# A two-layer recurrent block on one Trainium2 core: the 16 state products of a channel tile added in groups of four on GpSimd and then on TensorE, one bank for the up products instead of two, and the state rows stored in another order

## The chip, the core and the metric

The kernel runs on one core of a Trainium2 chip. The core has TensorE (PE, matrix products into eight PSUM banks), VectorE (DVE), ScalarE (ACT), GpSimd (POOL) and SyncE (SP), which issues most DMAs. The engines run their own instruction queues and wait for each other by semaphores alone. The metric is the device time of one execution in microseconds; lower is better.

## The reference, cut to what matters

Two layers over an input of 8 sequences x 256 tokens x 128 channels. Each layer normalises x, runs a selective state-space recurrence (`s`) and an expert network (`g`) on the result, and adds their product:

```
xn = _layernorm(x)
s = _L1_attn_ref(xn, ...)          # recurrence, 16 states for each channel
g = _silu(_L1_ffn_ref(xn, ...))    # 8 experts of 512 hidden units, each weighed per token
x = x + s * g
```

The parts of the second layer that matter here, for each sequence:

```
s = s * dA + (d_t * u_t)[..., None] * B_t[:, :, None, :]     # the state, 16 numbers a channel
y_t = jnp.einsum('bhdn,bhn->bhd', s, C_t)                    # the sum over the 16 states
h = jax.nn.silu(g) * u                                       # hidden units: gate and up product
expert_out = jnp.einsum('ebsf,efh->ebsh', h, w_down)
```

The second layer has 256 inner channels, so two tiles (m = 0, 1) of 128 partitions, and 16 states each: 32 recurrences, called chunks (c = 0 to 31), for every pair of sequences.

## The kernel before

The 8 sequences are worked on as 4 pairs of 512 tokens each; a tile is 128 partitions x 512 tokens in f32. The first layer runs over the four pairs, then the second layer does. The second layer's work on a pair (a pass) is cut into 32 slots (`UNITS`). In each slot every engine has a hand-written list of steps, and the order of the slots sets the order in each queue.

A slot of the second layer holds one unit u of the expert network and one chunk c of the recurrence:

- TensorE: for every unit three products for the gate (L1698 to L1700, in two banks in turn), the down product L1794 of unit u-3, and the up product L1784 of unit u-1. The gate products of four units stand together in the slots 3 and 0 of every four. Some slots also hold head products of the next pair (L1560, L1647, L1676 and others).
- ScalarE: the silu of the gate (L1472) for four units at a time, the decays (L1409) of the recurrence for four to five chunks, and the functions of the next pair's head.
- VectorE: the scan L841 of a chunk, the hidden product L955 (silu of the gate times the up product, read from its bank) of unit u-2, and the drive L834 of the next chunk, which reads half of the CB tile.
- GpSimd: for every chunk the product of state and C row (L1145 for the first of 16, L1149 for the rest, into `addend`), and the addition L1151 of `addend` to the running sum `product[:, m, :]`. All 15 additions of a tile are made here. GpSimd also weighs the tokens for each expert (L1208, into xw).
- SyncE: the loads of the rows B and C of each chunk, spread over 64 partitions each, into CB, a ring of four slots (`ROWS`). A load waits until GpSimd has read the chunk four before. The rows come from the DRAM tensor crow, laid out as state, kind (C or B), tokens.

When the 16 chunks of a tile are done, VectorE adds the kept input to the sum (`finish_y`, L961), and after the second tile TensorE multiplies with the output weights (L1837). This uses bank 0 (`Y_BANK`), in the first slots of the next pass.

The up products have two banks: `up_bank(u)` gives bank 5 for units below 6 and for odd units, and bank 0 (the `Y_BANK`, which the pass's end needs only for the output) for the even units from 6 on. So from unit 7 on an up product waits for the hidden product of the unit two before it (`up_before`):

```python
pe.wait_ge(hid_ready.sem, hid_ready.at1(i, up_before(u) + 1))
```

## Time and profile before

| | |
|---|---|
| Median of 3 runs | 751.04 us (750.94 to 751.63) |
| The profiled execution | 750.94 us |
| Its span in the trace | 748.8 us |
| Busy: PE, DVE, POOL, ACT | 593.4, 574.0, 546.9, 461.1 us |
| L1151 POOL (the additions) | 120 times, 1301 ns each |
| L1149 POOL (the products) | 120 times, 1279 ns each |
| L841 DVE (the scan) | 128 times, 1218 ns each |

The first layer fills the first 292 us or so; the four passes of the second layer follow. An engine's busy time is averaged over stages that have different limits, so the table says little by itself: the passes are to be read one by one. An f32 product of 128x512 shows as two records on PE, and records overlap, since products are pipelined. "Idle" in brackets at a row's end is the time in which the engine had nothing to do before it, with the instruction that ended the idle time.

### The profile page before, as it was taken

The numbers are of one execution on the slowest core, as the hardware profiler recorded it, in microseconds if no ns is written. First come the engines' busy times: TensorE is split into PE (matmuls) and PEld (weight loads), VectorE is DVE, ScalarE is ACT, GpSimd is POOL, SyncE is SP. The second block draws the span as 40 slices with busy tenths as digits, with TensorE's granted clock in tenths as the row PEclk, the third lists the DMA queues.
The fourth block names the chain that finished last, engine by engine and source line by source line (L and its number), as shares of the span: only waits on it lengthen the run. The fifth ranks groups of instructions, "written<-read, shape, count | busy, mean of one in ns | idle before, by whom it ended". The sixth has DMA issues, their size and how long they took to land. (4 is left out here: it accounts for less than half of the span.)

```text
span 748.8 us, 8019 instructions
## 1 busy us (share of the span) xinstructions
PE 593.4 (79%) x1910; PEld 321.6 (43%) x1910; DVE 574.0 (77%) x899; ACT 461.1 (62%) x724; POOL 546.9 (73%) x443
## 2 busy tenths in 40 slices
PE   4546999799437865898977899978899988887884
PEld 2211667576203323454443554444454444443432
DVE  6586678767668836988768988876988786888974
ACT  5844465765524357865687756776766775866450
POOL 2378646535566624899887799896799797699995
PEclk9557799999756985999999999999999998999998
DMA  8355977987587527587765677765567755676760
GB/s 258 120 182 190 334 262 263 353 318 211 159 262 249 148 64 178 157 198 183 187 172 145 161 196 195 173 183 141 153 185 195 186 154 155 155 197 174 218 168 17
DMA packets 71214, 142.22 MB, mean 190 GB/s; under 512 B 8352, under 2 KB 37088, under 8 KB 71168
## 3 DMA queue, kind: packets, MB, share of 16 engines
q1 hardware_dynamic: 67984, 130.74, 62.3%
q0 software_dynamic: 3184, 10.98, 4.2%
q8 instruction: 15, 0.25, 0.1%
q14 instruction: 31, 0.25, 0.1%
HBM read 133.23 MB, written 8.45 MB: 189 GB/s over the span
## 5 line engine op out<-in xcount | busy, mean ns | idle before, releaser
L1149 POOL TENSOR_TENSOR product<-state,CB 128x512 f32<-128x512 f32 x120 | 153.5, 1279 | 43.3 <-DVE state L841 38.5
L1151 POOL TENSOR_TENSOR product<-product 128x512 f32<-128x512 f32 x120 | 156.1, 1301 | 9.4
L841 DVE TENSOR_TENSOR_SCAN state<-decay,bank 128x512 f32<-128x512 f32 x128 | 155.9, 1218 | 8.3 <-POOL product L1149 0.4
L1784 PE MATMUL bank<-xw,wu 128*128 128x512 f32 x256 | 136.7, 618 | 17.0 <-DVE hid L955 17.0
L1794 PE MATMUL bank<-hid,wd 128*128 128x512 f32 x256 | 135.4, 612 | 12.5 <-DVE hid L955 12.5
L1472 ACT ACTIVATE sg<-bank 128x512 f32<-128x512 f32 x128 | 75.5, 597 | 88.8 <-PE bank L1700 80.0
L955 DVE TENSOR_TENSOR hid<-sg,bank 128x512 f32<-128x512 f32 x128 | 85.2, 666 | 46.2 <-PE bank L1784 44.6
L1708 PE MATMUL bank<-product,early 128*128 128x512 f32 x128 | 81.5, 734 | 46.4 <-POOL product L1163 46.4
L834 DVE TENSOR_TENSOR bank<-bank,CB 128x512 f32<-128x512 f32 x128 | 88.9, 695 | 17.2 <-DMA CB<-crow 15.5
L1698 PE MATMUL bank<-XH,wh 128*128 128x512 f32 x128 | 76.0, 594 | 23.0 <-ACT sg L1472 15.1
L1163 POOL TENSOR_TENSOR product<-state,CB 128x512 f32<-128x512 f32 x44 | 58.0, 1326 | 36.6 <-DVE state L827 30.7
L1409 ACT ACTIVATE decay<-delta,negA 128x510 f32<-128x510 f32 x128 | 82.2, 709 | 4.1 <-DVE delta L807 3.6
L1784 PEld LDWEIGHTS bank<-xw,wu 128*128 128x128 f32 x256 | 48.1, 194 | 83.3 <-issue 58.2
L827 DVE TENSOR_TENSOR_SCAN state<-decay,bank 128x512 f32<-128x512 f32 x64 | 78.0, 1219 | 4.4
L1794 PEld LDWEIGHTS bank<-hid,wd 128*128 128x128 f32 x256 | 47.6, 194 | 55.1 <-issue 31.2
L1708 PEld LDWEIGHTS bank<-product,early 128*128 128x128 f32 x128 | 25.1, 224 | 75.8 <-POOL product L1163 53.1
L1417 ACT ACTIVATE decay<-delta,negA 128x510 f32<-128x510 f32 x64 | 44.4, 713 | 14.5 <-DVE state L827 14.5
L1699 PE MATMUL bank<-XL,wh 128*128 128x512 f32 x128 | 53.3, 416 | 0.0
L1700 PE MATMUL bank<-XH,wl 128*128 128x512 f32 x128 | 53.1, 415 | 0.0
L1698 PEld LDWEIGHTS bank<-XH,wh 128*128 128x128 f32 x128 | 25.7, 201 | 52.8 <-ACT sg L1472 25.8
L1208 POOL TENSOR_TENSOR xw<-XR,cwb 128x512 f32<-128x512 f32 x32 | 42.9, 1342 | 6.1 <-DMA cwb<-cwrow 3.0
L1409 ACT ACT_TABLE_LOAD x32 | 41.1, 1283 | 0.6
(213 smaller groups left out, 960.4 us busy)
## 6 DMA issues: line engine op xcount, KB each, us to landing
CB<-crow SPq DMA_DIRECT2D x256, 256.0 KB, 4.1
CB<-crow SPq DMA_DIRECT2D x44, 512.0 KB, 5.0
cwb<-cwrow SPq DMA_DIRECT2D x32, 256.0 KB, 4.4
szm<-crow SPq DMA_DIRECT2D x11, 512.0 KB, 5.2
cwb<-crow SPq DMA_DIRECT2D x9, 512.0 KB, 5.6
xw<-Wg_dram SPq DMA_DIRECT2D x8, 256.0 KB, 6.4
wu<-Wu_dram SPq DMA_DIRECT2D x8, 256.0 KB, 7.4
wd<-Wd_dram SPq DMA_DIRECT2D x8, 256.0 KB, 6.7
```

The costliest lines, as they stand in the source:

```text
L827: v.tensor_tensor_scan(state[:, g % RING, :], place0(g), drive, 0.0, ALU.mult, ALU.add).then_inc(state_ready.sem, 1)
L834: v.tensor_tensor(drive, dx, CB[:, c % ROWS, 1, :], ALU.mult).then_inc(drive_ready.sem, 1)
L841: v.tensor_tensor_scan(state[:, c % RING, :], decay[:, PLACE[c], :], drive, 0.0, ALU.mult, ALU.add).then_inc(state_ready.sem, 1)
L955: v.tensor_tensor(hid[:, u % 2, :], sg[:, PLACE[u], :], bank[up_bank(u)][:, :], ALU.mult).then_inc(hid_ready.sem, 1)
L1149: p.tensor_tensor(addend, state[:, c % RING, :], cs, ALU.mult).then_inc(state_used.sem, 1)
L1151: ins = p.tensor_tensor(product[:, m, :], product[:, m, :], addend, ALU.add)
L1409: a.activation(by_batch(decay[:, PLACE[c], :])[:, :, 1:], by_batch(delta[:, m, :])[:, :, 1:], ACT.Exp, scale=negA[:, c:c + 1]).then_inc(de ...
L1472: a.activation(sg[:, PLACE[u], :], bank[stream_bank(u)][:, :], ACT.Silu).then_inc(silu_ready.sem, 1)
L1698: t.matmul(dst, wh[:, e, ws], XH[:, :], start=True, stop=False)
L1708: t.matmul(bank[Y_BANK][:, :], ident[:, :], product[:, g % RING_Y, :], start=(c == 0), stop=(c == N - 1)).then_inc(summed.sem, 1)
L1784: t.matmul(bank[up_bank(u)][:, :], wu[:, e, 128 * f:128 * f + 128], xw[:, e % 2, :], start=True, stop=True).then_inc(up_ps.sem, 1)
L1794: ins = t.matmul(bank[OUT_BANK][:, :], wd[:, u, :], hid[:, u % 2, :], start=(u == 0), stop=(u == UNITS - 1))
```

## The change

It has three parts, all of which touch the second layer, the third one both layers.

1. The running sum on GpSimd is cut into groups of four chunks (`PAIR`, `ENTRIES`: eight groups a pass). The first chunk of a group is multiplied straight into `product[:, e % 2, :]`, the other three are multiplied and added. The four groups of a tile are then summed on TensorE by a product with the identity into bank 0 (`sum_entry`), and `finish_y` reads that bank. GpSimd waits for the sum two groups back (`summed`) before it writes a product tile again. The slots of the eight sums are `SUMS1`: 7, 11, 14, 18, 22, 26, 30, and slot 2 of the next pass (34).
2. Bank 0 is taken by these sums, so all up products share bank 5, and each waits for the hidden product of the unit just before it.
3. crow is laid out as kind, state, tokens. A CB load then reads two runs of 512 numbers for a partition and not one run of 1024.

```diff
+PAIR = 4
+ENTRIES = C1 // PAIR
+SUMS1 = [max(CHUNKS1[PAIR * e + PAIR - 1] + SUM_LAG1, LATE + 1) for e in range(ENTRIES)]
...
-                src = crow[(g // N) % 2, 0, g % N:g % N + 1, :, :].rearrange("n k t -> n (k t)")
-                sp.dma_start(cb_pair(g).rearrange("p k t -> p (k t)"), src.to_broadcast((128, 2 * T))).then_inc(cb0_in[CB_OF[g]].sem, 16)
+                src = crow[(g // N) % 2, 0:1, :, g % N, :]
+                sp.dma_start(cb_pair(g), src.to_broadcast((128, 2, T))).then_inc(cb0_in[CB_OF[g]].sem, 16)
...
-                    src = crow[j % 2, m, N * h + n:N * h + n + 1, :, :].rearrange("n k t -> n (k t)")
-                    dst = CB[64 * h:64 * h + 64, c % ROWS, :, :].rearrange("p k t -> p (k t)")
-                    sp.dma_start(dst, src.to_broadcast((64, 2 * T))).then_inc(cb_in[c % ROWS].sem, 16)
+                    src = crow[j % 2, m:m + 1, :, N * h + n, :]
+                    sp.dma_start(CB[64 * h:64 * h + 64, c % ROWS, :, :], src.to_broadcast((64, 2, T))).then_inc(cb_in[c % ROWS].sem, 16)
...
-                v.tensor_tensor(hid[:, u % 2, :], sg[:, PLACE[u], :], bank[up_bank(u)][:, :], ALU.mult).then_inc(hid_ready.sem, 1)
+                v.tensor_tensor(hid[:, u % 2, :], sg[:, PLACE[u], :], bank[UP_BANK][:, :], ALU.mult).then_inc(hid_ready.sem, 1)
...
-                dve.wait_ge(group_ready.sem, group_ready.at1(i, m + 1))
+                dve.wait_ge(summed.sem, summed.at1(i, (m + 1) * N // PAIR))
...
-                v.tensor_tensor(yT[:, m, :], xd[:, m, :], product[:, m, :], ALU.add).then_inc(yT_ready.sem, 1)
+                v.tensor_tensor(yT[:, m, :], xd[:, m, :], bank[Y_BANK][:, :], ALU.add).then_inc(yT_ready.sem, 1)
...
+                e = c // PAIR
...
+                if c % PAIR == 0:
+
+                    pool.wait_ge(summed.sem, at(summed, max(e - PRODS + 1, 0)))
+                    p.tensor_tensor(product[:, e % PRODS, :], state[:, c % RING, :], cs, ALU.mult).then_inc(state_used.sem, 1)
...
-                    pool.wait_ge(group_ready.sem, at(group_ready, m))
+                    pool.wait_ge(group_ready.sem, at(group_ready, e))
...
+            def sum_entry(i, e):
+                if e == 0:
+
+                    pe.wait_ge(s_read.sem, s_read.at1(i, 0))
+                    pe.wait_ge(gated.sem, gated.at1(i, 0))
+                if e == N // PAIR:
+                    pe.wait_ge(yT_ready.sem, yT_ready.at1(i, 1))
+                pe.wait_ge(group_ready.sem, group_ready.at1(i, e + 1))
+                k = e % (N // PAIR)
+                t.matmul(bank[Y_BANK][:, :], ident[:, :], product[:, e % PRODS, :], start=(k == 0), stop=(k == N // PAIR - 1)).then_inc(summed.sem, 1)
...
-                t.matmul(bank[up_bank(u)][:, :], wu[:, e, 128 * f:128 * f + 128], xw[:, e % 2, :], start=True, stop=True).then_inc(up_ps.sem, 1)
+                pe.wait_ge(hid_ready.sem, hid_ready.at1(i, u))
+                t.matmul(bank[UP_BANK][:, :], wu[:, e, 128 * f:128 * f + 128], xw[:, e % 2, :], start=True, stop=True).then_inc(up_ps.sem, 1)
...
+                for e in now(SUMS1, u):
+                    sum_entry(i, e)
...
-    crow = nc.dram_tensor("crow", (2, J1, 2 * N, 2, T), F32, kind="Internal").ap()
+    crow = nc.dram_tensor("crow", (2, J1, 2, 2 * N, T), F32, kind="Internal").ap()
```

What stands in the queues changes at the places that follow. On TensorE, slots 12 to 14 of the first pass, before: the up products of units 11, 12 and 13 (`bank<-xw,wu`), the down products (`bank1<-hid,wd`), and the next pair's head products (`bank7`, `bank3`).

```order
L1784 MATMUL bank5<-xw,wu 128x512
L1794 MATMUL bank1<-hid,wd 128x512
L1784 MATMUL bank0<-xw,wu 128x512
L1560 MATMUL bank7<-xs,later 96x512
L1647 MATMUL bank3<-XNP,w_cv 128x512 x2
L1794 MATMUL bank1<-hid,wd 128x512
L1784 MATMUL bank5<-xw,wu 128x512
L1647 MATMUL bank3<-XNP,w_cv 128x512
L1647 MATMUL bank3<-XNP,later 128x512
```

The same place now (the line numbers of the changed kernel are smaller by 8 to 13):

```order
L1776 MATMUL bank5<-xw,wu 128x512
L1786 MATMUL bank1<-hid,wd 128x512
L1776 MATMUL bank5<-xw,wu 128x512
L1547 MATMUL bank7<-xs,later 96x512
L1634 MATMUL bank3<-XNP,w_cv 128x512 x2
L1786 MATMUL bank1<-hid,wd 128x512
L1776 MATMUL bank5<-xw,wu 128x512
L1698 MATMUL bank0<-product,early 128x512
L1634 MATMUL bank3<-XNP,w_cv 128x512
L1634 MATMUL bank3<-XNP,later 128x512
```

All three up products write bank 5, and the sum of the third group (`bank0<-product,early`, the identity lies in `early`) stands behind the up product of unit 13.

On GpSimd, chunks 2 to 5 of the first pass, before: product and addition for each chunk, with the residual (`so`) and the token weighing (`xw`) between chunks 4 and 5.

```order
L1149 TENSOR_TENSOR product<-state,CB 128x512
L1151 TENSOR_TENSOR product<-product 128x512
L1149 TENSOR_TENSOR product<-state,CB 128x512
L1151 TENSOR_TENSOR product<-product 128x512
L1149 TENSOR_TENSOR product<-state,CB 128x512
L1151 TENSOR_TENSOR product<-product 128x512
L1195 TENSOR_TENSOR so<-so,xr 128x512
L1208 TENSOR_TENSOR xw<-XR,cwb 128x512
L1149 TENSOR_TENSOR product<-state,CB 128x512
```

And now:

```order
L1136 TENSOR_TENSOR product<-state,CB 128x512
L1138 TENSOR_TENSOR product<-product 128x512
L1136 TENSOR_TENSOR product<-state,CB 128x512
L1138 TENSOR_TENSOR product<-product 128x512
L1132 TENSOR_TENSOR product<-state,CB 128x512
L1182 TENSOR_TENSOR so<-so,xr 128x512
L1195 TENSOR_TENSOR xw<-XR,cwb 128x512
L1136 TENSOR_TENSOR product<-state,CB 128x512
```

Chunk 4 begins a group and has no addition; the same holds for chunks 8, 12, 20, 24 and 28, so six additions a pass are gone. Over the whole program GpSimd has 24 instructions fewer and TensorE 32 products more; the order on ScalarE is unchanged, and on VectorE and SyncE only operands differ.

## Rows read from the trace of the kernel before

**Rows 1.** The page, part 4: the chain that ended last, by line.

```profile
POOL product L1149 4%; POOL product L1151 4%; POOL xw L1208 1%; DVE state L841 1%; DMA CB<-crow 1%; DVE bank L834 0%; PE bank L1784 0%; PE bank L1837 0%; PE bank L1794 0%; DVE bank L813 0%; DVE hid L955 0%; POOLq L248 0%; POOL delta L1227 0%; POOL xd L1231 0%; PE bank L1698 0%
```

**Rows 2.** Windows, one per pass: stretch, length, busy PE, PEld, DVE, ACT, POOL, clock.

```profile
292.00:407.00 115.00, 102.83 (x290) 53.67 (x290) 92.51 (x130) 81.06 (x117) 98.05 (x77) 0.95 0.68 172
407.00:521.50 114.50, 100.73 (x297) 52.41 (x296) 93.49 (x129) 79.05 (x114) 98.10 (x76) 0.97 0.68 175
521.50:637.50 116.00, 103.77 (x297) 53.88 (x297) 94.48 (x129) 79.26 (x113) 98.03 (x76) 0.94 0.65 170
637.50:739.00 101.50, 83.07 (x235) 40.66 (x234) 84.45 (x102) 58.61 (x80) 91.01 (x71) 1.00 0.62 166
```

**Rows 3.** Waits in the second pass, 407 to 521.5: total us, times, longest.

```profile
DVE hid L955 <- PE bank L1784: 13.6, 6, 4.8
POOL product L1149 <- DVE state L841: 10.7, 6, 3.6
...
DVE bank L834 <- DMA CB<-crow: 2.4, 2, 1.7
```

**Rows 4.** Waits in the last pass, 637.5 to 739.

```profile
DVE bank L834 <- DMA CB<-crow: 8.9, 11, 1.6
```

**Rows 5.** The chain in order of time, last pass: start us, us, what.

```profile
657.07 1.30 POOL xw L1208
...
726.94 1.28 POOL product L1151
```

**Rows 6.** The page, part 5: the additions on GpSimd.

```profile
L1151 POOL TENSOR_TENSOR product<-product 128x512 f32<-128x512 f32 x120 | 156.1, 1301 | 9.4
```

**Rows 7.** Timeline, units 12 to 15 of the second pass: start us, us, instruction.

```profile
449.39 1.02 PE L1794 MATMUL bank<-hid,wd 128*128 128x512 f32 x2
...
450.25 1.02 PE L1784 MATMUL bank<-xw,wu 128*128 128x512 f32 x2
...
451.35 0.66 DVE L955 TENSOR_TENSOR hid<-sg,bank 128x512 f32<-128x512 f32 x1
...
454.54 1.02 PE L1784 MATMUL bank<-xw,wu 128*128 128x512 f32 x2
...
456.47 0.66 DVE L955 TENSOR_TENSOR hid<-sg,bank 128x512 f32<-128x512 f32 x1
...
465.19 0.69 DVE L955 TENSOR_TENSOR hid<-sg,bank 128x512 f32<-128x512 f32 x1 [1.96 <-PE bank L1784]
```

**Rows 8.** Timeline, units 20 to 23 of the second pass.

```profile
481.86 0.66 DVE L955 TENSOR_TENSOR hid<-sg,bank 128x512 f32<-128x512 f32 x1
...
482.11 1.02 PE L1784 MATMUL bank<-xw,wu 128*128 128x512 f32 x2
...
491.75 0.69 DVE L955 TENSOR_TENSOR hid<-sg,bank 128x512 f32<-128x512 f32 x1 [2.32 <-PE bank L1784]
```

**Rows 9.** Timeline, units 25 to 29 of the second pass.

```profile
499.43 0.66 DVE L955 TENSOR_TENSOR hid<-sg,bank 128x512 f32<-128x512 f32 x1
...
502.93 0.80 PE L1698 MATMUL bank<-XH,wh 128*128 128x512 f32 x1 [4.67 <-ACT sg L1472]
...
507.36 1.92 PE L1784 MATMUL bank<-xw,wu 128*128 128x512 f32 x2
...
509.31 0.69 DVE L955 TENSOR_TENSOR hid<-sg,bank 128x512 f32<-128x512 f32 x1 [4.81 <-PE bank L1784]
...
514.33 0.51 PE L1698 MATMUL bank<-XH,wh 128*128 128x512 f32 x1 [1.62 <-DVE XL L948]
```

**Rows 10.** Window of the second pass, columns as in rows 2: the clock is 0.50.

```profile
503.00:509.00 6.00, 6.00 (x10) 3.42 (x11) 1.42 (x2) 4.04 (x7) 5.66 (x5) 0.50 0.92 237
```

**Rows 11.** Timeline, unit 29 of the last pass.

```profile
728.56 1.02 PE L1784 MATMUL bank<-xw,wu 128*128 128x512 f32 x2
```

**Rows 12.** The page, part 6: DMA issues, KB each, median us to landing.

```profile
CB<-crow SPq DMA_DIRECT2D x256, 256.0 KB, 4.1
...
cwb<-cwrow SPq DMA_DIRECT2D x32, 256.0 KB, 4.4
```

More of the change, by code:

```diff
@@ L187, in stream_before @@
     earlier = [k for k in items if stream_bank(k) == bank and STREAM.index(k) < at]
-    return earlier[-1] if earlier else None
-def up_bank(u):
-    return Y_BANK if u >= LATE and u % 2 == 0 else UP_BANK
-def up_before(u):
-    earlier = [k for k in range(u) if up_bank(k) == up_bank(u)]
     return earlier[-1] if earlier else None
@@ L408, in build @@
         state_ready, state_used = sig("state_ready", N, C1), sig("state_used", N, C1)
-        group_ready, summed = sig("group_ready", 0, J1), sig("summed", N, 0)
+        group_ready, summed = sig("group_ready", 0, ENTRIES), sig("summed", N, ENTRIES)
         hid_ps, hid_ready, down_done = sig("hid_ps", 0, UNITS), sig("hid_ready", 0, UNITS, 2), sig("down_done", 0, UNITS, 2)
@@ L529, in send_rows @@
                 for k, at in enumerate((0, 64)):
-                    sp.dma_start(crow[j % 2, m, 0:count, k, :], rows[at:at + count, m, :]).then_inc(rows_out.sem, 16)
+                    sp.dma_start(crow[j % 2, m, k, 0:count, :], rows[at:at + count, m, :]).then_inc(rows_out.sem, 16)
                 if layer == 1:
@@ L1130, in head1, with multiply1 @@
                     log_less(m, sp_c_ready.at1(j, m + 1))
-            def multiply1(i, c):
-                at = in1(i)
-                m, k = divmod(c, N)
+            def multiply1(at, c):
                 pool.wait_ge(state_ready.sem, at(state_ready, c + 1))
                 pool.wait_ge(cb_in[c % ROWS].sem, at(cb_in[c % ROWS], 32 * (c // ROWS + 1)))
+                e = c // PAIR
                 cs = CB[:, c % ROWS, 0, :]
-                if k == 0:
-                    if i == 0:
-                        pool.wait_ge(summed.sem, summed.at1(0, 0))
-                    else:
-                        pool.wait_ge(yT_ready.sem, yT_ready.at1(i - 1, m + 1))
-                    p.tensor_tensor(product[:, m, :], state[:, c % RING, :], cs, ALU.mult).then_inc(state_used.sem, 1)
+                if c % PAIR == 0:
+                    pool.wait_ge(summed.sem, at(summed, max(e - PRODS + 1, 0)))
+                    p.tensor_tensor(product[:, e % PRODS, :], state[:, c % RING, :], cs, ALU.mult).then_inc(state_used.sem, 1)
                 else:
-                    pool.wait_ge(group_ready.sem, at(group_ready, m))
+                    pool.wait_ge(group_ready.sem, at(group_ready, e))
                     p.tensor_tensor(addend, state[:, c % RING, :], cs, ALU.mult).then_inc(state_used.sem, 1)
                     pool.wait_ge(state_used.sem, at(state_used, c + 1))
-                    ins = p.tensor_tensor(product[:, m, :], product[:, m, :], addend, ALU.add)
-                    if k == N - 1:
+                    ins = p.tensor_tensor(product[:, e % PRODS, :], product[:, e % PRODS, :], addend, ALU.add)
+                    if c % PAIR == PAIR - 1:
                         ins.then_inc(group_ready.sem, 1)
@@ L1216, in slot1 @@
                 for c in now(CHUNKS1, u - 1):
-                    multiply1(i, c)
+                    multiply1(in1(i), c)
                 if u > 0 and late:
@@ L1776, in up1 @@
                     pe.wait_ge(wu_in.sem, wu_in.at0(0, 16 * E))
-                if up_before(u) is None:
-                    pe.wait_ge(hid_ready.sem, hid_ready.at1(i, 0))
-                else:
-                    pe.wait_ge(hid_ready.sem, hid_ready.at1(i, up_before(u) + 1))
-                if u == LATE:
-                    pe.wait_ge(s_read.sem, s_read.at1(i, 0))
-                    pe.wait_ge(gated.sem, gated.at1(i, 0))
-                t.matmul(bank[up_bank(u)][:, :], wu[:, e, 128 * f:128 * f + 128], xw[:, e % 2, :], start=True, stop=True).then_inc(up_ps.sem, 1)
+                pe.wait_ge(hid_ready.sem, hid_ready.at1(i, u))
+                t.matmul(bank[UP_BANK][:, :], wu[:, e, 128 * f:128 * f + 128], xw[:, e % 2, :], start=True, stop=True).then_inc(up_ps.sem, 1)
             def down1(i, u):
@@ L1829, in late1 @@
                     down1(i, UNITS - LAG1 + u)
+                for e in now(SUMS1, UNITS + u):
+                    sum_entry(i, e)
                 if u == 3:
@@ L1833, in late1 @@
                     pe.wait_ge(yz_ready.sem, yz_ready.at1(i, J1))
-                    pe.wait_ge(hid_ready.sem, hid_ready.at1(i, UNITS))
                     for k in range(TT):
```

## The prediction, made before the changed kernel ran

> **What bounds the kernel now.** I read the chain of waits first [rows 1]. For the second half of the time it is a chain of GpSimd work: products L1149, their additions L1151, and the token weighing L1208. That alone would promise a gain from taking additions off GpSimd. The chain tells only how the last of the four passes ends, however, so I then read the second layer pass by pass [rows 2]. In the first three passes (the pairs that start near 292, 407 and 521.5 us) TensorE is busy for 102.8 of 115.0, 100.7 of 114.5 and 103.8 of 116.0 us, and GpSimd for only 98 of each. In the last pass, which has no head of a next pair beside it, GpSimd is busy for 91.0 of 101.5 us and TensorE for 83.1.
>
> The waits say the same. In the second pass VectorE waits 13.6 us for the up product of TensorE (L1784), at six places, and GpSimd itself waits 10.7 us for states of VectorE [rows 3]. In the last pass the longest waits of VectorE are 8.9 us for loads of CB [rows 4]. Those loads can start only when GpSimd has released the slot of the ring, so GpSimd is what paces it. The chain stays almost wholly on GpSimd from 657.07 to 726.94 us and beyond [rows 5]. So there are **two regimes: TensorE paces three passes, GpSimd one.** The change takes load from GpSimd and gives it to TensorE.
>
> **The sizes.** An addition on GpSimd takes 1.30 us [rows 6]. An f32 product of 128x512 is two records on TensorE. At the full clock it holds the engine for 0.86 us (450.25 less 449.39 [rows 7]), and its result is ready 1.06 us after its start. Six additions fewer per pass are 7.8 us off GpSimd, eight identity products are 6.9 us on TensorE.
>
> **The second pass, unit by unit.** Units are numbered 0 to 31; up(u) is L1784 of unit u, hid(u) the product L955 that reads it. The sums of the groups, e0 to e7, stand behind up(6), up(10), up(13), up(17), up(21), up(25), up(29) and, for e7, in the next pass behind down(31). The new wait makes up(u) follow the end of hid(u-1). Before, from unit 7 on, two banks alternate and up(u) needed only hid(u-2).
>
> *Up to unit 15.* e0 and e1 are covered: up(11) stands right before the down of 449.39, so it started 0.86 earlier and was ready at 449.6; hid(11) reads it only at 451.35, and the two cost 1.72 us. Then up(12) ran at 450.25, although hid(11) ended at 452.01. Now it starts at about 452.15, **1.9 us later**. The 4.29 us of work between up(12) and up(13) follow without a gap, so up(13) moves from 454.54 to about 456.4 and hid(13) from 456.47 to 457.5. Behind it comes e2, 0.86 us. On the way to up(15) TensorE waited 0.7 us for ACT, which is given back. hid(15) starts when up(15) is ready (a wait of 1.96 us [rows 7]): the pass is 1.9 + 0.86 - 0.7 = **2.0 us late**.
>
> *Units 15 to 23.* e3 stands directly before the gate and up of unit 18, which VectorE waits for too: +0.86. Now up(21) (482.11) must follow hid(20), which ends at 481.86 + 0.66 = 482.52: +0.5. e4 is +0.86. Small gaps of TensorE before up(23) take back about 0.4. hid(23) waited 2.32 us for TensorE [rows 8], so all of it shows: **+1.8 us**.
>
> *Units 23 to 27.* e5 (0.86) and the wait of up(26) for hid(25), which ends at 500.09, fall into the 4.67 us in which TensorE waits for ACT until 502.93 [rows 9]. **Nothing added.** Cover gone, it would be 3 us.
>
> *Units 27 to the end.* e6 stands before the gate at 514.33 that waits for XL. up(29) now follows hid(28), about 1.3 us later than now, and the 1.62 us of waiting cover all but **0.5 us**. e7 falls into the start of the next pass, where TensorE waits for hid anyway: nothing.
>
> The sum is 2.0 + 1.8 + 0.5 = 4.3 us a pass, with the CB wait (2.4 us [rows 3]) given no credit, because up(15) comes from TensorE. The third pass shows the same waits at the same units, the first nearly so: **3 x 4.3 = +12.9 us**. The bounds are +6 (the sums alone where VectorE waits: 2.6 less the 0.7, near 2 a pass) and +18 (all eight sums less e7: 6.0 a pass).
>
> **The clock gives some back.** While TensorE waited until 502.93 the granted clock fell to half, 1.2 GHz: the six gate products, the down and up(27) then ran until 509 at 0.50, up(27) taking 1.92 us instead of 1.02, and hid(27) waited 4.81 us for it [rows 9, 10]. With up(26) moved to 500.2 the idle stretch before the gate shrinks from 4.7 to some 1.9 us. The stretches of 1.6 us in this pass ran on at the full clock (0.97 over the pass). If the clock holds, some 2.7 us come back in each of the passes two and three and up to 2 in the first, whose mean clock is 0.95 against 0.97 [rows 2]. I take **-5 us**, of a range from 0 to -8.
>
> TensorE: Matmul & The Clock Gate of the Trainium skill (section "HAM oscillation") says the same from the other side, that waits between bursts cost the clock. Followed to its end, the added work would be partly free; that is the second rival below.
>
> **The last pass.** GpSimd would need 7.8 us less. TensorE takes over: of every four units two have two gates each. Four downs and ups are 6.9, four gates of 0.70 are 2.8, a sum 0.86, together 10.5 us, and about 1 to 1.3 us are lost because TensorE may no longer run ahead of VectorE into the heavy units. GpSimd's 69.9 us between the two rows hold 22.5 units, 12.4 us for four, against 11.5 to 11.8. Gained are 0.6 to 0.9 us for four units, some 4 to 5 us over 27, while the end gets one sum more (1.3 us until VectorE can read it). I take **-3 us**; -8 would be the additions in full, +1 a pass in which TensorE's waits eat everything.
>
> **What costs nothing, and the new waits.** yT's addition (L961) reads a bank now, as L955 and L834 do, at 0.69 us either way. Behind a sum on TensorE stand the next gates, downs and ups; each sum waits for its group. The nearest case is e6 of the last pass: its addition starts at 726.94 and ends 1.28 later [rows 5], and e6 stands behind up(29), which starts at 728.56 [rows 11]. GpSimd is 1.2 us early even now, and gains 1.3 us with every addition dropped. A product slot is free when the sum two groups back is done, one unit before GpSimd asks. If this cover went, each group would hold TensorE for up to 1.3 us.
>
> **The loads.** Each partition of CB now comes in two runs of 2 KB instead of one of 4 KB, as many bytes. The load of cwb has runs of 2 KB on 128 partitions and lands in 4.4 us, CB's in 4.1 for the same 256 KB [rows 12]. So 0 to 0.3 us for a load that is waited for. There are 11 such waits in the last pass and 2 in the second, so at most 0.3 x 17 = +5, and I take **+0.5**: with GpSimd lighter few of them set the pace. Perfetto Trace Analysis of the Trainium skill (section "DMA Optimizations") warns that transfers should grow from 2 KB to 4 KB, which speaks against this edit; the two medians in the rows differ by 7% only, and by these the sum stays as it is.
>
> **Sum.** 750.94 (the profiled execution, 2.1 us over its span) + 12.9 - 5 - 3 + 0.5 = 756.3; the median is 0.1 above that execution: **756.4 us**.
>
> **Rivals.** *1. GpSimd paces all passes (faster).* The CB waits of VectorE show GpSimd's lag also in the middle passes. If the sums fall into TensorE's gaps, the last pass gains 7.8 us and each of the others its CB waits, 2.4 us as in the second: 751 - 15 = 736 us, and half of it still 743.5. It decides if hid(15) and hid(23) follow CB and GpSimd rather than up; the 13.6 us of waits for L1784 speak against it. Chance 0.12. *2. The clock returns nearly all.* TensorE, more densely fed, stays at 2.4 GHz throughout: -8 instead of -5 and half of the stretches' sums absorbed: 751 + 9 - 8 - 1 = 751. Chance 0.13. *3. The single bank costs more.* Every up from unit 7 on waits for hid and every hid for up, and four units take 12.5 instead of 11.5 us in all passes: another 0.5 x 6 groups x 4 = 12 us, 768. For it: TensorE did run ahead, at up(12) by 1.8 us and at up(21) by 0.4. Against: VectorE has 1.9 us of other work (drive and scan) between two hids, which covers the 1.2 us of an up. Chance 0.15. *4. TensorE waits for GpSimd's groups*, or the runs cost their full 5 us: 761 us, chance 0.06. The forecast keeps 0.54.
>
> That the change does nothing is excluded: the order of the two programs shows 24 additions fewer on GpSimd and 32 products more on TensorE.
>
> **Range.** 749 to 766 leaves out rival 1 and a good half of rival 3. A measurement of this kernel tells about 0.2%, 1.5 us, from no change. Faster by more: 0.13; within: 0.12; slower: 0.75.
>
> **What would show it.** Waits of VectorE for L1784's successor rise from 13.6 us a pass, and GpSimd's waits for states rise in the middle passes by about the 7.8 us it no longer works plus the growth. Each of the first three passes is 1 to 5 us longer, the last 2 to 4 shorter; the half-clock stretch near unit 27 is gone in at least one pass. up(u) starts within 0.15 us of hid(u-1)'s end in at least half of the units from 7 on. Wrong would be: passes of 112 us or less (rival 1), or four units of the last pass at 12 us or more (rival 3).

## The result, and the profile after

| | before | after |
|---|---|---|
| median of the runs | 750.99 us | **776.51 us** (770.21 to 777.67, 4 runs) |
| profiled execution | 750.94 us | 772.59 us, span 770.8, mean clock 0.91 |

The changed kernel is slower: ratio 1.033, 95% interval 1.028 to 1.039. Timed again beside the experiments it took 776.80 against 750.99 us (1.031 to 1.039). The forecast was 756.4 us, range 749 to 766: the sign is right, and the size is 20 us short.

The windows, one per pass, answer to [rows 2].

```profile
302.00:421.00 119.00, 108.77 (x302) 53.86 (x302) 90.21 (x130) 80.40 (x115) 90.71 (x71) 0.96 0.66 165
421.00:542.50 121.50, 110.35 (x313) 54.28 (x312) 91.76 (x129) 79.20 (x114) 89.66 (x70) 0.97 0.67 165
542.50:662.50 120.00, 110.12 (x314) 55.08 (x313) 91.78 (x129) 79.23 (x114) 89.62 (x70) 0.97 0.63 165
662.50:760.50 98.00, 90.67 (x256) 44.84 (x254) 82.04 (x101) 59.53 (x81) 82.93 (x65) 1.00 0.71 173
```

TensorE is busy for 6 to 10 us more a pass, and GpSimd for 7 to 8.5 us less. The first three passes are longer by 4 to 7 us, the last is shorter by 3.5. But the first pass also begins at 302 instead of 292: **10 us are lost before the changed loops run at all.** The table gives the start of hid(0) of each pass in the profiled executions, and of the last hid, as the shift against before (297.71, 410.50, 525.11, 640.49 and 736.80 us). The experiments stand in the same table.

| kernel | median us | pass 1 | 2 | 3 | last | hid(31) |
|---|---|---|---|---|---|---|
| after, first profile | 776.5 | +10.0 | +14.0 | +21.1 | +25.0 | +21.4 |
| after, second profile (e9) | 776.8 | +10.0 | +17.1 | +25.6 | +29.4 | +25.8 |
| e1 layout alone | 762.4 | +10.1 | +11.4 | +14.1 | +14.1 | +16.1 |
| e5 layout, first layer | 760.8 | +10.6 | +9.8 | +11.1 | +11.0 | +11.0 |
| e6 layout, second layer | 753.8 | +2.8 | +4.1 | +6.7 | +6.6 | +6.9 |
| e7 padded rows | 757.0 | +8.5 | +9.3 | +9.1 | +9.1 | +9.5 |
| e10 layout in 16 loads | 752.3 | -1.6 | -1.5 | -1.6 | -1.7 | -1.5 |
| e2 sums and one bank | 758.6 | -0.5 | +3.6 | +9.0 | +11.1 | +7.3 |
| e3 one bank alone | 758.2 | +0.4 | +3.6 | +4.9 | +4.7 | +6.5 |
| e8 sums cut to 32 columns | 748.0 | -1.0 | +1.8 | +3.2 | +3.0 | -1.1 |
| e4 last pass only | 746.7 | -1.4 | -0.7 | -0.7 | -0.7 | -4.8 |
| e11 the same, two banks | **741.1** | 0.0 | -1.6 | -0.2 | -2.5 | -11.6 |
| e12 e4, groups of two | 760.8 | +1.2 | +1.1 | +1.1 | -1.2 | +9.0 |
| e16 e11, groups of two | 743.0 | +0.7 | +0.6 | -1.0 | -2.5 | -9.0 |
| e18 e11, six products more | 752.8 | +0.2 | +0.2 | -2.2 | -3.3 | -4.1 |
| e13 blocks early | 747.1 | -2.2 | -2.2 | -1.8 | -1.9 | -1.9 |
| e14 layout, blocks early | 753.0 | +0.5 | +1.3 | +0.3 | -1.0 | +0.4 |
| e15 e11, blocks early | **738.1** | -3.9 | -7.1 | -7.2 | -7.2 | -16.2 |
| e17 change, blocks early | 767.2 | +2.9 | +8.9 | +17.0 | +21.1 | +17.7 |

A profile is one execution and may lie some us from its kernel's median (before, timed beside the experiments, ran from 745.1 to 757.3 us, medians 750.2 to 751.2). So the medians decide on the size, and the columns tell the place.

The waits of the second pass, 421 to 542.5 (total us, times, longest), answer to [rows 3]:

```profile
DVE hid L946 <- PE bank L1776: 20.6, 12, 4.0
POOL product L1136 <- DVE state L832: 16.2, 10, 4.4
...
POOL product L1132 <- DVE state L832: 6.2, 3, 2.8
```

VectorE waits for the up product 12 times instead of 6, for 20.6 instead of 13.6 us; GpSimd waits for states 22.4 instead of 10.7. Units 11 to 15 of that pass, first VectorE and then TensorE (to [rows 7]):

```profile
467.60 0.69 DVE L946 TENSOR_TENSOR hid<-sg,bank 128x512 f32<-128x512 f32 x1 [0.90 <-PE bank L1776]
470.50 0.66 DVE L946 TENSOR_TENSOR hid<-sg,bank 128x512 f32<-128x512 f32 x1
473.86 0.69 DVE L946 TENSOR_TENSOR hid<-sg,bank 128x512 f32<-128x512 f32 x1 [0.79 <-PE bank L1776]
478.84 0.69 DVE L946 TENSOR_TENSOR hid<-sg,bank 128x512 f32<-128x512 f32 x1 [1.57 <-PE bank L1776]
483.35 0.69 DVE L946 TENSOR_TENSOR hid<-sg,bank 128x512 f32<-128x512 f32 x1 [1.90 <-PE bank L1776]
```

```profile
468.43 1.10 PE L1776 MATMUL bank<-xw,wu 128*128 128x512 f32 x2
...
472.80 1.02 PE L1776 MATMUL bank<-xw,wu 128*128 128x512 f32 x2
473.65 1.02 PE L1698 MATMUL bank<-product,early 128*128 128x512 f32 x2
```

up(12) starts at 468.43, 0.14 us after hid(11)'s end at 468.29: it runs behind hid now, as foretold. The sum e2 stands behind up(13). hid(11), hid(13) and hid(14), which waited for nothing before, now wait for TensorE.

The clock, a window after unit 26 of this pass and the hid(27) that follows (to [rows 9, 10]):

```profile
525.90:529.20 3.30, 3.30 (x6) 1.68 (x5) 0.00 (x0) 2.73 (x4) 2.71 (x3) 0.50 0.91 274
```

```profile
529.94 0.69 DVE L946 TENSOR_TENSOR hid<-sg,bank 128x512 f32<-128x512 f32 x1 [4.05 <-PE bank L1776]
```

The half clock fills 3.3 us here, where [rows 10] have 6.0, and hid(27) still waits 4.05 us. In the first pass of this execution, whose unit 27 lies at 408 us, it is gone (the second profile, e9, still has 3.3 us of it there):

```profile
395.00:415.00 20.00, 16.22 (x44) 7.63 (x43) 15.82 (x21) 17.34 (x24) 13.71 (x12) 1.00 0.59 162
```

GpSimd has a wait that it did not have before. The first product of the second pass:

```profile
424.76 1.27 POOL L1132 TENSOR_TENSOR product<-state,CB 128x512 f32<-128x512 f32 x1 [4.42 <-PE bank L1698]
```

It waits 4.4 us for a sum on TensorE, and so it does at the start of the third and the last pass. The first group of a pass waits for all sums of the pass before, so for e7 too, although its own tile is free one sum earlier. With three shorter waits at the fourth group this makes six, 16.8 us in all.

DMA issues, KB each and median us to landing (to [rows 12]):

```profile
CB<-crow SPq DMA_DIRECT2D x256, 256.0 KB, 5.0
CB<-crow SPq DMA_DIRECT2D x44, 512.0 KB, 6.4
cwb<-cwrow SPq DMA_DIRECT2D x32, 256.0 KB, 5.5
```

CB takes 5.0 us where it took 4.1. cwb, which the change doesn't touch and whose 4.4 us was my yardstick, takes 5.5. So **most loads that share the DMA engines land later**, other loads among them (Wg_dram 6.4 to 7.6; Wu_dram, at 7.4 and 7.3, does not). The page counts 95,792 packets for the same 142.2 MB, where it counted 71,214. The first layer's CB loads of 512 KB took 5.0 us before.

### The profile page after: what moved, and what is told of

The parts are those of the page before. It is cut to its first block and busy times, and to the rows that moved or that the text cites. A ratio compares the mean times of both kernels' runs of the same rounds, so it can differ in the third digit from the quotient of the medians.

```text
span 770.8 us, 8087 instructions
## 1 busy us (share of the span) xinstructions
PE 626.0 (81%) x1974; PEld 330.0 (43%) x1974; DVE 564.1 (73%) x899; ACT 461.3 (60%) x724; POOL 513.7 (67%) x419
## 2 busy tenths in 40 slices
DMA packets 95792, 142.24 MB, mean 185 GB/s; under 512 B 8353, under 2 KB 37089, under 8 KB 95745
## 5 line engine op out<-in xcount | busy, mean ns | idle before, releaser
L1776 PE MATMUL bank<-xw,wu 128*128 128x512 f32 x256 | 139.8, 628 | 27.1 <-DVE hid L946 26.7
L1136 POOL TENSOR_TENSOR product<-state,CB 128x512 f32<-128x512 f32 x96 | 123.1, 1282 | 52.1 <-DVE state L832 49.4
L1786 PE MATMUL bank<-hid,wd 128*128 128x512 f32 x256 | 133.1, 602 | 0.0
L1138 POOL TENSOR_TENSOR product<-product 128x512 f32<-128x512 f32 x96 | 124.3, 1295 | 7.5
L1706 PE MATMUL bank<-product,early 128*128 128x512 f32 x128 | 83.4, 749 | 46.7 <-POOL product L1150 46.7
L825 DVE TENSOR_TENSOR bank<-bank,CB 128x512 f32<-128x512 f32 x128 | 88.7, 693 | 12.8 <-DMA CB<-crow 11.7
L1776 PEld LDWEIGHTS bank<-xw,wu 128*128 128x128 f32 x256 | 43.8, 192 | 108.8 <-issue 59.5
L1150 POOL TENSOR_TENSOR product<-state,CB 128x512 f32<-128x512 f32 x44 | 58.1, 1326 | 37.2 <-DVE state L818 30.0
L1132 POOL TENSOR_TENSOR product<-state,CB 128x512 f32<-128x512 f32 x32 | 40.9, 1278 | 35.9 <-DVE state L832 19.1
```

Of the source, the lines that this page charges most:

```text
L825: v.tensor_tensor(drive, dx, CB[:, c % ROWS, 1, :], ALU.mult).then_inc(drive_ready.sem, 1)
L1136: p.tensor_tensor(addend, state[:, c % RING, :], cs, ALU.mult).then_inc(state_used.sem, 1)
L1138: ins = p.tensor_tensor(product[:, e % PRODS, :], product[:, e % PRODS, :], addend, ALU.add)
L1706: t.matmul(bank[Y_BANK][:, :], ident[:, :], product[:, g % RING_Y, :], start=(c == 0), stop=(c == N - 1)).then_inc(summed.sem, 1)
L1776: t.matmul(bank[UP_BANK][:, :], wu[:, e, 128 * f:128 * f + 128], xw[:, e % 2, :], start=True, stop=True).then_inc(up_ps.sem, 1)
L1786: ins = t.matmul(bank[OUT_BANK][:, :], wd[:, u, :], hid[:, u % 2, :], start=(u == 0), stop=(u == UNITS - 1))
```

## The experiments

Every kernel was timed in five rounds beside before; the intervals are at 95%.

### Which part costs what

e1: before, with the layout alone (the crow lines of the diff above).

> The kernel before with the third part of the change alone: crow is stored (k, n, t) instead of (n, k, t), so a load of one partition of CB is two runs of 2 KB a long way apart where it was one of 4 KB. Theory A (the miss is the crow layout): the layer before the four passes loses the whole 10.0 us by which the changed kernel reached up(0) of the first pass late, the landings of every transfer of that stretch grow as they did there (CB of the first layer 5.0 to 6.4 us, the sorted blocks 6.1 to 7.5), and the time is 761 us or more; the passes themselves may lose some more to CB landing 0.9 us later. Theory B (my record: a load that nobody waits for costs nothing): 751.5 us, at most 756, and the 10 us of the first layer belong to something else in the change, such as where the sums stand on TensorE. I now hold A.

Measured 762.42 us, ratio 1.0148 (1.0116 to 1.0180). The first layer loses 10.1 us, as in A.

e2: the change with the old layout.

> The changed kernel with crow put back to (n, k, t): parts one and two alone (sums of four products on TensorE, one bank for the up product). Theory A (the layout made the miss): up(0) of the first pass comes at the time of before, within 1 us, the three first passes are 4 to 5 us longer each and the last 3 us shorter, and the time is 751 + 4 + 5 + 4 - 3.5 = 760 us, near 756.4, the sum on record. Theory B (the miss lies in the passes or is chance in the first layer): 770 us or more, with the first layer 10 us late again.

Measured 758.60, ratio 1.0110 (1.0082 to 1.0139). The first layer loses nothing; the passes are 4.1, 5.4 and 2.1 us longer, the last 3.8 shorter. Theory A: parts one and two cost what the record gave them, within 3 us.

e3: before, one bank.

```diff
-    return Y_BANK if u >= LATE and u % 2 == 0 else UP_BANK
+    return UP_BANK
```

> The kernel before, old crow, and only the second bank for the up product of units 12 and later taken away; no sum on TensorE. Theory A (as the record prices it: the bank holds up(12) and up(21) back, each sum on TensorE adds its 0.86 us three times before its passes' unit 23): the bank alone costs 1.9 - 0.7 at unit 12 and 0.1 to 0.5 at unit 21, so 1 to 2 us in each of four passes, 755 to 759 us if the clock falls near unit 27 as before. Theory B (the bank makes the larger part, since a hand-over from hid to up stands in every unit once the two run in turn: 12 units of a pass ended so in the changed kernel, against 7): 4 us or more in each pass, 767 us. Theory C (the bank costs nothing, all is the sums): 751 us.

Measured 758.22, ratio 1.0116 (1.0089 to 1.0144). A by its time, 7 us in all, but not spread as A had it: +3.2, +1.2, -0.2 and +1.8 in the four passes. That e2 takes no longer is because its last pass gains back what its sums cost in the others.

e4: sums and one bank in the last pass only (`if i == PAIRS - 1` around the new branches, the old ones elsewhere).

> The kernel before in its first three passes, old crow throughout; in the last pass alone GpSimd adds groups of four and TensorE sums them in the Y bank, with one bank for the up product. In the changed kernel the last pass was 3.6 us shorter than before, the other three longer. Theory A (the gain is the last pass's own, because there no next head fills DVE and TensorE and GpSimd's 12th chunk was late): 751 - 3.6 = 747.4 us. Theory B (the last pass was short in the changed kernel only because it began with CB rows already loaded or with its backlog handed to it by the pass ahead): 751 us or above.

Measured 746.73, ratio 0.9949 (0.9925 to 0.9974). A: the gain is the last pass's own.

### The layout

e5 gives the first layer a tensor of its own, `crow0`, in the new layout, and leaves `crow` in the old one; e6 does the reverse. e7 keeps the old order and pads each row:

```diff
-                src = crow[(g // N) % 2, 0, g % N:g % N + 1, :, :].rearrange("n k t -> n (k t)")
+                src = crow[(g // N) % 2, 0, g % N:g % N + 1, :, 0:T]
...
-    crow = nc.dram_tensor("crow", (2, J1, 2 * N, 2, T), F32, kind="Internal").ap()
+    crow = nc.dram_tensor("crow", (2, J1, 2 * N, 2, T + 16), F32, kind="Internal").ap()
```

> The kernel before with the new layout (k, n, t) for the first layer's rows alone, in a tensor of their own; the second layer's loads are those of before. Theory A (the 10 us are the first layer's own: its 64 loads of 512 KB, each now of two 2 KB runs a partition, slow every transfer beside them, whatever the second layer does): up(0) of the first pass 9 to 11 us later than before, CB 512 KB landing 6.4 us, the passes themselves at the pace of before, 760 us. Theory B (the layout of the second layer's first loads, which start before the first layer ends, makes the delay): 752 us.

> The kernel before with the new layout for the second layer's rows alone (256 loads of 256 KB, landing 4.9 instead of 4.1 us); the first layer as before. Theory A (here the loads run ahead of their readers, so the slower landing costs little: with the layout in both layers the first pass took 1.4 us more, the second 2.7, the third 0, the last 2): 1 to 4 us, 753 to 755 us. Theory B (nothing at all, the 4 us there were the clock's scatter): 751.5 us. Theory C (as much for each load as in the first layer): 765 us or more.

> The kernel before, order (n, k, t) kept, but with 64 bytes of nothing behind each row of crow, in both layers, so that each partition of a load is again two runs of 2 KB, now 64 bytes apart. Theory A (the cost is the number of runs, twice as many packets for the same bytes): packets near 95,800, CB landings of 5.0 and 6.4 us, up(0) of the first pass 10 us late, 761 to 763 us, as with the layout of the change. Theory B (the cost is the distance between the two runs, 64 KB in the change): 751 to 753 us.

e5 took 760.79 (1.0081 to 1.0151), e6 753.83 (0.9994 to 1.0055), e7 757.03 (1.0042 to 1.0086). So nearly all of the cost is the first layer's; A holds in e5, and e6's 2.9 us (-0.1 to +0.6%) agrees with its A without excluding B. e7 has e1's packets (95,790), but CB lands in 4.2 and 5.9 us, not 4.9 and 6.4, and 6 us are lost instead of 11. **Both readings were half right:** more runs cost even side by side, and their distance costs nearly as much again. For the loads of 256 KB alone, nearly all of the later landing comes with the distance (4.1, 4.2 and 4.9 us). The padding also shifts where each row starts, and no run tells that from the distance.

Next: how do these loads, which hardly anybody waits for, cost 10 us? The windows 75 to 90 us, before and e1:

```profile
75.00:90.00 15.00, 13.42 (x52) 9.34 (x52) 12.97 (x14) 7.13 (x15) 10.22 (x10) 0.75 0.95 339
```

```profile
75.00:90.00 15.00, 6.09 (x16) 3.30 (x14) 9.76 (x10) 3.60 (x8) 9.06 (x8) 0.76 0.90 266
```

The DMA engines were busy for 0.95 of this stretch **before** (last but one column), at 339 GB/s. With the layout they are at 0.90 and move 266 GB/s, and every engine works less. e10 puts only the 16 loads of the second pair, whose time this is, into the new layout:

```diff
+                if g // N == 1:
+                    dst, src = cb_pair(g), crow0[1, 0:1, :, g % N, :].to_broadcast((128, 2, T))
```

> The kernel before with the new layout in 16 loads only, those of the first layer's second pair (of 64 in that layer). In the runs with the layout in the first layer 7 to 8 us of its 10 came in one place, between 76 and 91 us, where the queues of before moved 339 GB/s at 0.95 of their time: the packs and blocks of the sorted tokens are loaded there at once with the rows of the second pair. Theory A (a load costs time only where the queues are full): up(0) of the first pass 6 to 9 us late from these 16 loads alone, 757 to 760 us. Theory B (each load costs about the same): a quarter of 10 us, so 753.5 us.

Measured 752.34 (0.9995 to 1.0046): A falls; B, with its 2.5 us, lies within the interval. The loads of the full stretch alone don't do it, though the DMA share there is 0.99 in the profile of e10. What TensorE waits for tells more. The transposes of the second sorted block in before (its weight load), e1, and the profiled run of e6, whose first layer is that of before (757.4 us, the longest of its runs):

```profile
83.42 0.20 PEld L1600 LDWEIGHTS bank<-early,hid 128*128 128x128 f32 x2 [0.88 <-DMA hid<-sorted_in]
```

```profile
90.86 0.69 PE L1599 MATMUL bank<-early,hid 128*128 128x128 f32 x2 [5.99 <-DMA hid<-sorted_in]
```

```profile
87.47 0.69 PE L1600 MATMUL bank<-early,hid 128*128 128x128 f32 x2 [4.21 <-DMA hid<-sorted_in]
```

This block was asked for at 76.26, 79.11 and 76.18 us and landed after 7.1, 11.7 and 11.2. (The times of 79.7 and 82.0 us that two of the expectations give as its request are those of the third block.) In e1 it was also asked for 2.9 us later. The other profiled executions agree: the block took 12.1 us in the changed kernel, 13.1 in e9, 11.2 in e5 and 12.6 in e7, all late, but 7.3 in e2 and 7.5 in e10, which are not. What makes it land late is not shown: e6 has the old loads beside it and was late, e10 has the new ones in full DMA engines and was not.

The down product of the first block stands behind it on TensorE. What waited for that, in e1 from 76 to 104 us:

```profile
POOL wd L1102 <- PE bank L1622: 13.1, 2, 11.0
```

```profile
SPq L546 <- ACT hid L1439: 11.6, 2, 9.7
```

GpSimd stands 11.0 us at one pack load, and SyncE 9.7 us at the store of the first block, with the next CB loads behind it. (Before, the longest were 2.4 and 2.2.) e6's profiled run has the same late block with no load of its first layer changed but the tensor that its rows come from, `crow0` (the scans behind it are 6.4 us late, hid(0) still 2.8). I read it as **a hazard of before too**, which the layout turns into the rule. If so, an earlier request must help, and in before as well:

```diff
+LOAD_AT = LOAD_AT[:1] + [at - 2 for at in LOAD_AT[1:]]
```

> The kernel before, with the sorted blocks 1 to 14 loaded two slots earlier (the first as before). A control for the next: what the move brings where the layout is the old one. In the profiled run of before, the second block (asked for at 79.71 us) was there at 83.4 and TensorE waited 0.9 us for it; in one profiled run with the first layer's loads unchanged it was there only at 87.5, and the layer lost 6.4 us. Theory A (that landing is a hazard in some runs of before too): 1 to 4 us less, 747 to 750 us. Theory B (no effect with the old layout): 751 us.

> The layout of the change in both layers, on the kernel before, and the same two slots earlier for blocks 1 to 14. In the kernel with the layout alone (762.4 us) 7 to 8 of the first layer's 10 us came where TensorE waited 5.2 us for the second block, which was asked for at 82.0 and landed at 89.9, and where SyncE's queue and GpSimd then waited 9 us for the down product behind it. Theory A (the layout costs through that one late block): most of the 8 us go, 754 to 757 us. Theory B (the queues are simply full in 75 to 91 us, and an earlier request only makes another transfer late): 761 to 763 us, up(0) still 9 to 10 us late.

e13 took 747.05 (0.9906 to 0.9962), e14 752.98 (0.9983 to 1.0060). Against e1, e14 has 9.4 us back. But before gains 3.9 us by the same move, so the comparison that counts is e14 with e13: **with early blocks in both the layout still costs 5.9 us**, without them 11.2. About half of its cost, 5.3 us, goes with the late block; where the other half lies is not shown by the medians. (In the profiles the first layer's part falls from 10.1 to 2.7 us, hid(0) of e14 against e13.) In e14 the block was asked for at 77.28, and TensorE waited 0.33 us:

```profile
84.33 0.15 PEld L1600 LDWEIGHTS bank<-early,hid 128*128 128x128 f32 x1 [0.33 <-DMA hid<-sorted_in]
```

A holds in e13; in e14 the time is 1 us better than A had it, because A left out what the move brings by itself. The same edit on the whole change, beside the change itself:

> The whole change once more, beside the same runs of before as the parts. The parts alone came to 11.2 us (layout) and 7.4 us (sums and one bank), together 18.6, while the change itself came to 25.5 on the day it was first timed. Theory A (the parts add up): 768 to 771 us. Theory B (they make each other worse, as loads that land later meet TensorE and DVE at hand-overs that have no slack any more): 775 us or more again.

> The whole change (776.8 us beside before at 751.0), with blocks 1 to 14 asked for two slots earlier. With the layout alone the earlier request took 9.4 us off (762.4 to 753.0), on before 3.9. Theory A (the layout's cost in the whole change is mostly the same late block): 9 to 11 us less, 766 to 768 us, and up(0) of the first pass within 2 us of before. Theory B (the 7 us by which the change exceeds the sum of its parts are tied to the first layer too): 760 to 762 us. Theory C (the block is not what makes the whole change late): 774 us or more.

e9 took 776.80 (1.0308 to 1.0392), e17 767.18 (1.0167 to 1.0259). The earlier request brings 9.6 us, as theory A of e17 said (hid(0) is 2.9 us late where A had at most 2). 3.9 of them before gains too, so the change as such pays 5 to 6 us through the late block. e9's B holds as well: the change costs 25.8 us, its parts 11.2 + 7.4 = 18.6. The 7 us between don't go with the block. In the table they lie in the first three passes: 19.4 us longer in e9, 18.2 in e17, 11.6 in e2. Two reasons can be read. VectorE's waits for CB over the three passes, in before, e1, e2 and e9:

```profile
DVE bank L834 <- DMA CB<-crow: 6.6, 7, 1.7
```

```profile
DVE bank L833 <- DMA CB<-crow: 14.0, 11, 3.0
```

```profile
DVE bank L826 <- DMA CB<-crow: 3.6, 3, 1.7
```

```profile
DVE bank L825 <- DMA CB<-crow: 9.9, 7, 3.0
```

With the old layout the sums and the one bank make VectorE late, and half of its CB waits vanish behind that. With the new one 6.3 us of them stand beside 57 us of waits for up (59 in e2), so less is covered. And GpSimd waits 19.3 us for the sums in e9, 15.2 in e2. That either of these is the 7 us is read from the rows, not tested: **the 7 us stay open.**

### The sums against the bank

e8: e2 with narrow sums; 480 of the 512 columns are left out of y's sum.

```diff
-                t.matmul(bank[Y_BANK][:, :], ident[:, :], product[:, e % PRODS, :], start=(k == 0), stop=(k == N // PAIR - 1)).then_inc(summed.sem, 1)
+                t.matmul(bank[Y_BANK][:, 0:32], ident[:, :], product[:, e % PRODS, 0:32], start=(k == 0), stop=(k == N // PAIR - 1)).then_inc(summed.sem, 1)
```

> Parts one and two of the change with the old layout, each sum on TensorE cut to 32 of its 512 columns (480 columns of y are left out of the sum, so y is not computed in them). It tells the 0.86 us of a sum from its wait and from its bank. The same kernel with full sums took 758.6 us, the bank alone 758.2. Theory A (TensorE's time counts: sums that lie between up(u-1) and up(u) delay every hand-over of theirs, 3 a pass by 0.86 us): 758.6 - 4 x 2.6 = 748 us. Theory B (the bank alone makes the first three passes longer, the sums' columns lie in TensorE's idle time): 756 to 758 us. GpSimd's six adds less a pass are in all of these kernels, so the last pass is some 4 to 5 us shorter in each.

Measured 748.04 (0.9909 to 0.9968): A's number to the us, but partly by luck. A took 2.6 us from each of four passes; the last pass is as short in e8 (-4.1) as in e2 (-3.8). Over the first three the shift grows by 11.6 us in e2 and by 4.0 in e8: **2.5 us a pass are the columns of the sums**, and 1.3 the rest, which agrees with the 4.3 us of the bank in e3. The medians differ by 10.6 us, the shifts at hid(31) by 8.4.

### The last pass

e11 adds to e4, for the last pass alone:

```diff
+    return UP_BANK if u < LATE or u % 2 else HEAD_BANK if i == PAIRS - 1 else Y_BANK
```

e12 has `PAIR = 2` in e4; e16 has it in e11, with `PRODS = 4`. e18 adds six products to e11:

```diff
+                    if e % (N // PAIR):
+                        pool.wait_ge(group_ready.sem, at(group_ready, e))
+                        step(p.tensor_tensor(addend, state[:, c % RING, :], cs, ALU.mult))
```

> Sums on TensorE in the last pass alone, as in the kernel that took 746.7 us, but the up product has two banks there again: the head's bank, which nobody uses in that pass. With one bank 10 units of the last pass began their hid product at the end of their up product; with two in the same pass of before none did. Theory A (these hand-overs cost 0.3 to 0.5 us each, beside the sums): 742 to 744 us. Theory B (GpSimd's products pace the last pass, and DVE only waits less): 746 to 747 us.

> Sums in the last pass alone and one bank there, but groups of two products instead of four: 16 sums on TensorE instead of 8, and GpSimd has 16 additions in the pass instead of 24 (30 before). Theory A (GpSimd paces the last pass at 1.3 us an addition, less what waits take back): six additions less brought 4.5 us, eight more bring another 2 to 6, 741 to 744 us. Theory B (TensorE's sums of 0.86 us at hand-overs now eat it): 746 us or more.

> The best kernel so far with groups of two and four product buffers, in the last pass alone. With groups of two and two buffers GpSimd waited 9.9 us at unit 4 for the first sum, which TensorE makes only at unit 7, and the time was 760.8 us. Theory A (that wait was the whole loss, and fewer additions on GpSimd are worth 1.3 us each): the wait is gone, eight additions less bring 2 to 6 us, 735 to 739 us. Theory B (TensorE's 16 sums of 0.86 us now pace the last pass): 743 us or more.

> The kernel with the sums in the last pass alone and two banks (741.1 us), to whose last pass six products of 128x512 on GpSimd are added at the heads of the groups, written to a tile that nobody reads: GpSimd then has as many instructions in the pass as in before. Theory A (the last pass is shorter because GpSimd has six instructions of 1.3 us less): the 9 us of gain go back, 748 to 751 us. Theory B (the gain is the order in which TensorE takes over the sum, and GpSimd's number doesn't matter, as eight additions less brought nothing in the run with groups of two): 741 to 743 us.

e11 took **741.09** (0.9840 to 0.9924). The gain beyond e4 is 5.6 us, more than A asked. e12 took 760.83 (1.0103 to 1.0184), and neither theory saw why:

```profile
659.40 1.29 POOL L1149 TENSOR_TENSOR product<-state,CB 128x512 f32<-128x512 f32 x1 [9.94 <-PE bank L1741]
```

With two product buffers the third group, now at chunk 4, waits for the first sum, which stands at slot 7. e16 removes that wait and takes 742.99 (0.9837 to 0.9923), no better than e11: theory B. e18 takes 752.84 (0.9986 to 1.0047), theory A and 2 us more: 11.8 us for six instructions of 1.3 us. The windows of the last pass in e11, e18 and e16:

```profile
635.00:734.00 99.00, 89.95 (x271) 46.85 (x270) 83.98 (x105) 59.63 (x81) 83.94 (x66) 1.00 0.68 170
```

```profile
634.20:742.00 107.80, 92.29 (x271) 47.36 (x270) 84.86 (x105) 59.65 (x81) 91.88 (x72) 0.98 0.61 156
```

```profile
635.00:737.00 102.00, 94.93 (x287) 50.52 (x286) 84.73 (x105) 59.61 (x80) 73.70 (x58) 1.00 0.69 166
```

GpSimd goes from 83.9 to 91.9 us busy and the pass grows by about as much, so six fewer instructions were the gain. Ten us less again (73.7) bring nothing: TensorE is at 94.9 of 102, and GpSimd waits for states 13 us (9.5 and 3.7 us by its two lines). Of the two sizes tried, four is no worse and needs half the buffers.

> The best kernel so far (sums in the last pass alone, two banks for the up product there, 741.1 us) with blocks 1 to 14 asked for two slots earlier. As for the kernel before: theory A 737 to 740 us, theory B 741 us.

e15 took **738.10** us, ratio 0.9817 (0.9778 to 0.9855): 1.8% below before, the best of all, and its theory A.

## Why the prediction was wrong, by its own steps

The 20.1 us are three amounts, from the medians: the layout 11.2 instead of 0.5 (**10.7**), parts one and two 7.4 instead of 4.9 (**2.5**), and **7** that they cost together only.

- *What bounds the kernel*: right. TensorE paces three passes and GpSimd one (e3, e8, e18). But I read the second layer alone. The first layer, which takes nearly 300 us, had no row, though part three reaches into it.
- *The loads*: **the step that failed.** I compared two landing times, priced only the waits for CB, and put the bound at +5 from those. The layout alone cost 11.2 us (e1), 9.9 of them in the first layer (e5). The loads share 16 DMA engines with others, which were busy for 0.95 of the time between 75 and 90 us. The block that TensorE waited 0.9 us for became one of 6 us, and three in-order queues stood behind it. e14 against e13 shows 5.3 of the 11.2 us to go with that block; the other 5.9 remain with early blocks, and no run says where.
- The yardstick inside that step was two medians that differed by 7% (cwb and CB). CB took 22% longer to land in the changed kernel (4.1 to 5.0). With the halved runs side by side it took 4.2 (e7), so the yardstick missed the distance of the runs and what they do to other loads. Perfetto Trace Analysis of the Trainium skill (section "DMA Optimizations") advises to batch 2 KB transfers into 4 KB or more. The times here agree with its direction: both layouts with 2 KB runs are slower (757.0 and 762.4 us).
- *Unit by unit, 4.3 us a pass*: the right mechanism, too small. Less the 5 us of the clock it makes 7.9 us over three passes; e2 shows 11.6, of which 2.5 a pass are the sums (e8). In the second pass of the changed kernel it was +4.2 to unit 15 (forecast 2.0) and +3.9 to unit 23 (1.8), with hid(11) and hid(14) hit as well, which I had as covered. (In e2 it was 2.4 and 5.6.)
- *The clock*: -5 was forecast, and the shift shrinks by 1.8, 1.4 and 1.4 us between units 23 and 27 of the three passes, 4.6 in all; in the second profile by 0.1, 1.4 and 1.3. So between 2.8 and 4.6 us came back there. The mean clocks of the passes are 0.96, 0.97 and 0.97 against 0.95, 0.97 and 0.94. The second pass has no more than before, because in it the clock also falls near 490 us (0.91 from 480 to 500), where it was 1.00 from 395 to 500 before.
- *The last pass*: -3 forecast, -3.6 measured in both profiles of the change. Its mechanism is shown by e18. The one bank takes 5.6 us of the gain away (e11 against e4); the record had this loss, as 1 to 1.3 us in four units.
- *What costs nothing, and the new waits*: missed. A product slot was to be free one unit before GpSimd asks; GpSimd waits six times for a sum, 16.8 us in all. No run removes this wait alone, so its price is open.
- *Rivals*: none was the cause. The fourth named the runs, but with waits for CB as its price. Rival 3 gave 768 for a bank that costs 3 us a pass and more; e3's 7 us in all refute it. Rival 1 fell with TensorE's waits.
- *What would show it*: the first three passes grew by 4.0, 7.1 and 3.9 us, so the second lies outside the 1 to 5 foretold; the last is within its 2 to 4. up(u), taken from its weight load, starts within 0.15 us of hid(u-1)'s end in 53 of the 100 units from 7 on (foretold: half); by the product itself it is 49. The waits for up rose, and those of GpSimd for states by 11.7 us in the second pass.

## What to carry to other kernels

Before a transfer's cost is put at nothing, look at every layer that uses it, and ask what else lands there and who stands behind that. A full stretch is where to look first, but e10 shows that a high DMA share alone does not tell the price. An edit of the layout can be paid by its neighbours. And when a remedy is tried, try it on the kernel before as well (e13), or its own gain is taken for the cost that it cures. Give a piece of work that moves load between engines only to the stretch where the receiving engine has room, and look there for a bank or buffer which that stretch leaves free.

## What was not expected of the hardware

- Two 2 KB runs 64 bytes apart land later than one of 4 KB in the loads of 512 KB (5.9 against 5.0 us) and hardly later in those of 256 KB (4.2 against 4.1), and runs 64 KB apart later still (6.4 and 4.9): e7, e1.
- The landing of one 128 KB block took 7.1 us in one execution and 11.2 in another, with the same loads of that layer around it (before, e6), and 7.5 us with a DMA share of 0.99 (e10).
- Six GpSimd instructions, 7.8 us by their durations, cost 11.8 us by the medians (8.3 by the shifts of the two profiles) in a pass that GpSimd paces: VectorE's waits for CB, whose slots are freed later, rose from 4.4 to 11.1 us (e11, e18).
